# Compact row maxima, a third residual buffer, and ternary masks on GpSimd in a two-layer transformer kernel

## The diff under test

The maxima take 32 columns in place of 512, so one transpose replaces four and the eviction covers 32 partitions of 128 columns. `xW` has three buffers (`MID`). The third ternary weight `t3` is loaded by ScalarE's queue during the last batch's `output` and no longer at the start of `prep`. The masks "below the lower threshold" are written by GpSimd (`q_neg`), between its other preparation; VectorE combines them as before. The order of the preparation is changed: ScalarE sums absolute values before it rounds the layer-1 weights, VectorE sums `t3` first and makes the thresholds earlier.

```diff
-        xW = [sb(f"xW{i}", NT * D) for i in range(2)]
+        xW = [sb(f"xW{i}", NT * D) for i in range(MID)]          # MID = 3
...
-            nmx = sb("nmx", 4 * P, F32, inner)
-            nmT = sb("nmT", 4 * P, F32R, inner)
+            nmx = sb("nmx", HEADS * NT, F32, inner)
+            nmT = sb("nmT", P, F32R, inner)
...
+        def max_col(h, kg):
+            return (h * KV + kg) * NT
...
+        def tern_part(j, i):
+            w, src = (w3q, t3) if j == 2 else (w12q, t12)
+            c = slice(i * 512, (i + 1) * 512) if j == 2 else slice(j * TW + i * 512, j * TW + (i + 1) * 512)
+            return w[:, c], src[:, c]
...
             def mid_out(b):
                 sp.wait_ge(o_xs, b + 1)
-                sp.dma_start(xs_b[b], v2(xW[b % 2], NT)).then_inc(xs_out[b % 2], 16)
-                if b + 2 < BATCHES:
-                    sp.wait_ge(xs_out[b % 2], 16 * (b // 2 + 1))
-                    sp.dma_start(v2(xW[b % 2], NT), x_b[b + 2]).then_inc(xw_in[b % 2], 16)
+                sp.dma_start(xs_b[b], v2(xW[b % MID], NT)).then_inc(xs_out[b % MID], 16)
+                if b + MID < BATCHES:
+                    sp.wait_ge(xs_out[b % MID], 16 * (b // MID + 1))
+                    sp.dma_start(v2(xW[b % MID], NT), x_b[b + MID]).then_inc(xw_in[b % MID], 16)
...
 # GpSimd, prep (after the five row_e products)
-                for i in range(4):
+
+                def part_lo(i):
                     c = slice(i * 512, (i + 1) * 512)
                     pool.wait_ge(q_hi, i + 1)
                     ops.tensor_tensor(wb_lo[:, c], wb_raw[:, c], wb_hi[:, c].bitcast(F32), ALU.subtract).then_inc(q_lo, 1)
-                    yield
+
+                part_lo(0)
+                yield
+                for n in range(9):
+                    j, i = n // 3, n % 3
+                    if i == 0:
+                        pool.wait_ge(q_thr, 1)
+                    w, src = tern_part(j, i)
+                    ops.tensor_scalar(w, src, thr[:, 3 + j:4 + j], None, ALU.is_lt).then_inc(q_neg, 1)
+                    yield
+                    if n in (0, 2, 4):
+                        part_lo(n // 2 + 1)
+                        yield
...
 # ScalarE, attend
-                take(bS[0], nmT[:, :], a_nm, b + 1, a_nmT)
+                take(bS[0][0:HEADS * NT, 0:P], nmT[0:HEADS * NT, :], a_nm, b + 1, a_nmT)
...
-                    act.dma_start(max_row(h).bitcast(F32), nmT[64 * h:64 * h + 4, :].bitcast(F32)).then_inc(nm_in, 16)
+                    act.dma_start(max_row(h).bitcast(F32), nmT[max_col(h, 0):max_col(h + 1, 0), :].bitcast(F32)).then_inc(nm_in, 16)
...
 # ScalarE, output (new) and prep (removed)
+                if b == BATCHES - 1:
+                    act.dma_start(t3[:, :], tern3).then_inc(c_in["b3"], 16)
...
-                act.dma_start(t3[:, :], tern3).then_inc(c_in["b3"], 16)
...
 # VectorE, prep: the absolute sums of t3 now come first, then the gates, then (moved forward) the thresholds
+                dve.wait_ge(q_tot, 1)
+                sums = thr[:, 0:3]
+                link(ops.tensor_reduce(sums, bG[1][:, 0:6].rearrange("p (j i) -> p j i", i=2), AX.X, ALU.add))
+                link(ops.tensor_scalar(sums, sums, 1.0 / (FFN_HID * D), QUANT_EPS, ALU.mult, ALU.add))
+                link(ops.tensor_scalar(thr[:, 3:6], sums, -0.5, None, ALU.mult))
+                ops.tensor_scalar(sums, sums, 0.5, None, ALU.mult).then_inc(q_thr, 1)
...
-                        link(ops.tensor_scalar(w[:, c], src[:, c], thr[:, 3 + j:4 + j], None, ALU.is_lt))
-                        ops.scalar_tensor_tensor(out=w[:, c], in0=src[:, c], scalar=thr[:, j:j + 1], in1=w[:, c].bitcast(F32),
-                                                 op0=ALU.is_gt, op1=ALU.subtract).then_inc(q_w, 1)
...
+                    dve.wait_ge(q_neg, n + 1)
+                    ops.scalar_tensor_tensor(out=w, in0=src, scalar=thr[:, j:j + 1], in1=w.bitcast(F32),
+                                             op0=ALU.is_gt, op1=ALU.subtract).then_inc(q_w, 1)
...
 # TensorE, attend, and prep
-                for i in range(4):
-                    ins = tr(bS[0][:, i * P:(i + 1) * P], nmx[:, i * P:(i + 1) * P])
-                ins.then_inc(a_nm, 1)
+                tr(bS[0][0:HEADS * NT, 0:P], nmx[:, :]).then_inc(a_nm, 1)
...
-                for _ in range(9):
+                for _ in range(5):
                     yield
                 pe.wait_ge(q_abs_act, 4)
```

More of the change, by code:

```diff
@@ L66 @@
 TW = KD * FPAD
-LATE = 27968
+LATE = 27968 - 512
 TILES_AT = 2 * W_A + 4 * NT * D + 3 * SHID + 4 * 3 * P
@@ L79 @@
 AHEAD = 3
+MID = 3
 DRAIN = {
@@ L211, in build @@
             vv = [sb(f"vv{i}", NT * KV * 32, F32, inner) for i in range(2)]
-            nmx = sb("nmx", 4 * P, F32, inner)
-            nmT = sb("nmT", 4 * P, F32R, inner)
+            nmx = sb("nmx", HEADS * NT, F32, inner)
+            nmT = sb("nmT", P, F32R, inner)
+            sb("to_probs", 8 * P - HEADS * NT - P - NT * D, F32, inner)
             pT = [sb(f"pT{i}", 2 * 512, F32, inner) for i in range(3)]
@@ L266, in build @@
         block = ctx.enter_context(nc.Block())
-        xl_in, xw_in, xs_out = (ring(n, 2) for n in ("xl_in", "xw_in", "xs_out"))
+        xl_in, xw_in, xs_out = ring("xl_in", 2), ring("xw_in", MID), ring("xs_out", MID)
         c_in = {n: sem(f"{n}_in") for n in ("ident", "rope", "shared", "b1", "b2", "b3", "b4")}
         e_in, qkv_in = ring("e_in", E_LOADS), ring("qkv_in", KD)
-        setup, setup_r, bias_r, nm_in = sem("setup"), sem("setup_r"), sem("bias_r"), sem("nm_in")
+        setup, setup_r, nm_in = sem("setup"), sem("setup_r"), sem("nm_in")
         wa_rest_lo = sem("wa_rest_lo")
@@ L285, in build @@
         scat, h_out, id_zero, ix_in = ring("scat", 2), sem("h_out"), sem("id_zero"), ring("ix_in", 4)
-        m_tab, m_pick, m_rows = sem("m_tab"), sem("m_pick"), sem("m_rows")
+        m_tab, m_pick = sem("m_tab"), sem("m_pick")
         m_in, m_out = ring("m_in", 4), ring("m_out", 4)
         m_ps, m_hi, m_lo, m_up, m_th, m_hid, m_dn, m_y = (sem(f"m_{n}") for n in ("ps", "hi", "lo", "up", "th", "hid", "dn", "y"))
-        q_abs_act, q_abs_dve, q_tot, q_thr, q_w, q_hi, q_lo = (sem(f"q_{n}") for n in ("abs_act", "abs_dve", "tot", "thr", "w", "hi", "lo"))
-        w_gate = sem("w_gate")
+        q_abs_act, q_abs_dve, q_tot, q_thr, q_neg, q_w, q_hi, q_lo = (sem(f"q_{n}") for n in ("abs_act", "abs_dve", "tot", "thr", "neg", "w", "hi", "lo"))
+        prep_dve = sem("prep_dve")
+        GATES, ROW_NUMBERS, BIASES = TOPK, TOPK + 1, TOPK + 2
         xb_in, gat, o_out = ring("xb_in", 4), ring("gat", 2), ring("o_out", 4)
@@ L445, in _ @@
             sp.dma_start(id_d.rearrange("(p n) o -> p (n o)", p=P), pT[0][:, 0:ROWS // P].bitcast(U32)).then_inc(id_zero, 16)
-            for b in range(2):
+            for b in range(MID):
                 sp.dma_start(v2(xW[b], NT), x_b[b]).then_inc(xw_in[b], 16)
@@ L705, in _ @@
             pool.wait_ge(m_dn, NTILE)
-            pool.wait_ge(m_rows, 1)
+            pool.wait_ge(prep_dve, ROW_NUMBERS)
             for i in range(4):
@@ L903, in prep @@
                 act.dma_start(br_f[:, :], brows).then_inc(c_in["b4"], 16)
-                act.dma_start(t3[:, :], tern3).then_inc(c_in["b3"], 16)
-                act.wait_ge(c_in["b1"], 16)
-                for i in range(4):
-                    c = slice(i * 512, (i + 1) * 512)
-                    ops.activation(wb_hi[:, c], wb_raw[:, c], ACT.Copy).then_inc(q_hi, 1)
-                    yield
                 act.wait_ge(c_in["b2"], 16)
@@ L915, in prep @@
                         yield
+                act.wait_ge(c_in["b1"], 16)
+                for i in range(4):
+                    c = slice(i * 512, (i + 1) * 512)
+                    ops.activation(wb_hi[:, c], wb_raw[:, c], ACT.Copy).then_inc(q_hi, 1)
+                    yield
                 act.wait_ge(c_in["b4"], 32)
@@ L1064, in maxima @@
                 a, g, h = u // 4, u // 2 % 2, u % 2
-                dst = nmx[:, g * 2 * P:(g + 1) * 2 * P].rearrange("p (st h n) -> p h st n", st=NT, h=2)[:, h, :, a]
+                c = max_col(h, 2 * a + g)
+                dst = nmx[:, c:c + NT]
                 dve.wait_ge(a_sc1, at(b, 16, u + 1))
@@ L1096, in output @@
             def output(b):
-                x = xW[b % 2]
-                dve.wait_ge(xw_in[b % 2], 16 * (b // 2 + 1))
+                x = xW[b % MID]
+                dve.wait_ge(xw_in[b % MID], 16 * (b // MID + 1))
                 dve.wait_ge(o_wo, b + 1)
@@ L1227, in prep @@
                 n = BATCHES * TOPK * NT
+                dve.wait_ge(c_in["b3"], 16)
+                for i in range(2):
+                    c = slice(i * FPAD, (i + 1) * FPAD)
+                    ops.tensor_reduce(asum[:, 4 + i:5 + i], t3[:, c], AX.X, ALU.add, apply_absolute_value=True).then_inc(q_abs_dve, 1)
+                    yield
                 dve.wait_ge(r_wsel, BATCHES)
@@ L1236, in prep @@
                 for k in range(TOPK):
```

(34 more changed lines are left out.)

## The computation

```
x = x + attention(layernorm(x))              # 16 heads of 16, 8 key/value heads, RoPE, softmax
x = x + experts(layernorm(x))                # top 2 of 8 experts per token, plus the shared expert
x = x + linear_attention(layernorm(x))       # A = sum(normalised K * V); Y = A * Q; Y @ W_out.T + b + X
x = x + ternary_ffn(layernorm(x))

def quantize(w):                             # the three weights of the last step, 704 x 256 each
    gamma = mean(abs(w))
    return clip(round(w / (gamma + 1e-8)), -1, 1)     # here: (w > gamma/2) - (w < -gamma/2)
```

## Where the time went without the edit

| what | before |
| --- | --- |
| time, median of 3 (lowest to highest) | 668.01 us (665.16 to 668.89) |
| profiled execution: its own time, its span | 663.46 us, 661.7 us |
| mean granted TensorE clock | 0.938 of full speed |
| busy share: TensorE, VectorE, ScalarE, GpSimd | 77%, 63%, 42%, 42% |
| chain that ended last: TensorE, VectorE, ScalarE, DMA | 50%, 24%, 11%, 6% |
| VectorE idle until a load of `xW` landed | 8.3 us, once |
| eviction `nmT` (ScalarE, 128x512) | 0.60 us, 8 times |
| transposes of `nmx` (TensorE) | 32, 0.27 us each, overlapped |
| gather of a tile's rows, issued by GpSimd | 0.96 us each, 39 times |

### Its profile

One profiled execution on the slowest core, in us unless ns is written; L12 is line 12 of the kernel. 1 busy time (PEld: TensorE's weight loads), 2 busy tenths in 40 slices (PEclk: granted clock), 3 DMA queues, 4 the chain that ended last, 5 costly groups with the idle time before them and its releaser, 6 DMA issues.

```text
span 661.7 us, 10483 instructions
## 1 busy us (share of the span) xinstructions
PE 512.7 (77%) x3562; PEld 414.3 (63%) x3562; DVE 417.6 (63%) x1057; ACT 277.8 (42%) x587; POOL 281.2 (42%) x385
## 2 busy tenths in 40 slices
PE   3657698888888888887758788894377889988866
PEld 2434456556564756565558788784266778877765
DVE  4643647667685757567346756794466778776643
ACT  2526463736456463724523346642023233333322
POOL 4355524626264554503224646521675554423200
PEclk9677989999999999988997999999598999999998
DMA  8600010101001010100431356234311101100000
GB/s 306 279 2 16 3 33 1 49 17 49 18 13 38 1 49 1 49 3 1 165 115 41 112 121 196 89 88 137 128 40 32 49 11 39 49 17 17 1 17 32
DMA packets 31636, 40.09 MB, mean 61 GB/s; under 512 B 9664, under 2 KB 27584, under 8 KB 30688
## 3 DMA queue, kind: packets, MB, share of 16 engines
q1 hardware_dynamic: 26304, 25.83, 11.8%
q0 software_dynamic: 4432, 9.33, 5.3%
q10 hardware_dynamic: 848, 4.26, 1.7%
HBM read 27.25 MB, written 12.03 MB: 59 GB/s over the span
## 4 chain that ended last, share of the span: by engine, by line
PE 50%; DVE 24%; ACT 11%; DMA 6%; issue 4%; POOL 2%; ACTq 1%; SPq 0%; another core or an unknown queue 0%; DVEq 0%; POOLq 0%
PE bank_p L1377 4%; DVE nmx L1067 4%; PE bank_c L1478 3%; PE bank_s L1377 3%; ACT pT L839 3%; PE bank_s L1509 3%; PE bank_c L1459 3%; PE bank_g L1381 3%; PE bank_p L1381 2%; PE bank_g L1383 2%; PE bank_g L1382 2%; PE bank_p L1382 2%; PE bank_p L1383 2%; PE bank_p L1755 2%; PE bank_p L1756 2%
## 5 line engine op out<-in xcount | busy, mean ns | idle before, releaser
L839 ACT ACTIVATE pT<-bank_s 128x512 f32<-128x512 f32 x128 | 69.5, 596 | 39.7 <-PE bank_s L1509 38.8
L1067 DVE TENSOR_REDUCE nmx<-bank_c 128x2 f32<-128x512 f32 x70 | 48.1, 687 | 30.3 <-PE bank_c L1478 25.4
L662 POOL DMA_INDIRECT xt<-h_rows,tb_x x39 | 37.6, 965 | 44.1 <-PE bank_s L1377 21.2
L552 POOL TENSOR_TENSOR rt<-raw,rope_sb 128x384 f32<-128x384 f32 x14 | 14.0, 997 | 85.0 <-ACT raw L771 65.5
L1478 PE MATMUL bank_c<-kT,qT 64*128 64x256 f32 x140 | 35.7, 336 | 14.8 <-DVE nmx L1067 13.6
L1509 PE MATMUL bank_s<-qT,kT 64*128 64x512 f32 x128 | 36.4, 512 | 10.8 <-ACT pT L839 6.8
L702 POOL DMA_INDIRECT yg<-y_rows,row x32 | 31.2, 976 | 28.8 <-DMA y_rows<-yt 20.1
L1067 DVE TENSOR_REDUCE nmx<-bank_s 128x2 f32<-128x512 f32 x53 | 34.4, 684 | 13.8 <-PE bank_s L1478 9.0
L1478 PEld LDWEIGHTS bank_c<-kT,qT 64*128 64x128 f32 x140 | 21.5, 191 | 34.4 <-DVE nmx L1067 27.3
L989 DVE TENSOR_TENSOR mh_lo<-bank_s,mh_hi 128x512 fp32r<-128x512 f32 (+1 forms) x42 | 27.1, 646 | 16.1 <-ACT mh_hi L759 16.0
L1459 PE MATMUL bank_c<-pT,vv 128*32 128x256 f32 x512 | 35.5, 396 | 1.4 <-ACT pT L839 1.2
(11 more groups left out here) (300 smaller groups left out, 1777.7 us busy)
## 6 DMA issues: line engine op xcount, KB each, us to landing
y_rows<-yt SPq DMA_DIRECT2D x39, 128.0 KB, 2.0
we_raw<-in_w_e SPq DMA_DIRECT2D x4, 1216.0 KB, 12.2
xL<-in_x SPq DMA_DIRECT2D x8, 256.0 KB, 3.0
xW<-in_x SPq DMA_DIRECT2D x8, 256.0 KB, 2.7
h_rows<-hB SPq DMA_DIRECT2D x8, 256.0 KB
x_mid<-xW SPq DMA_DIRECT2D x8, 256.0 KB, 2.2
xB<-x_mid SPq DMA_DIRECT2D x8, 256.0 KB, 4.3
out_y<-xB SPq DMA_DIRECT2D x8, 256.0 KB, 2.1
```

The source lines that it names most:

```text
L839: ops.activation(probs(a, h, tc), bS[h], ACT.Exp).then_inc(a_exp, 1)
L1067: ops.tensor_reduce(dst, first_bank(b, u).rearrange("p (st n) -> p st n", st=NT), AX.X, ALU.max, negate=True).then_inc(a_max, 1)
```

## Timing with the edit

New time over old: 0.9852, so faster.

The kernel after takes 656.55 us (median of 4 runs, 653.86 to 658.52) against 666.81 us for the kernel before beside it: a ratio of 0.9852, 95% interval 0.9815 to 0.9889, so 10 us or 1.5% faster. Executions more than 1.5% above the fastest of their kernel are left out, which are two of the nine with the masks back on VectorE. The profiled execution after took 656.21 us, with a span of 654.4 us and a mean granted clock of 0.936; the one of before took 663.46 us, 3 us under its median, so the two traces lie only 7.3 us apart.

The account below looks back on a forecast made before the run. Where TensorE runs expert tiles beside the last attention batch and weight preparation, the kernel waits in three places. Gains of 6 (third buffer), 2.0 (early load), 1.5 (masks) and 1.5 us (maxima) sum to 11: 668 to 657 us, range 650 to 664.

Parts of the forecast that it names:

- The main cause of the gain: Last batch's residual add: a third buffer issues its load a batch earlier, moving router and scatter forward, counted as 6 us.
- the other 5 us of the sum: Weight preparation and attention: 2.0 us for the third weight's load, 1.5 us for GpSimd's masks, 1.5 us for compact maxima.
- The third weight's early load: Weight preparation: the weight arrives before it is needed, so VectorE's 2.0 us of idle before the absolute sums go.
- another term: Third buffer at the last residual add: 6 us taken of 8, as the third weight's load delays small row-number loads.
- The masks on GpSimd: From 433 to 454 us: nine masks leave VectorE, some 4 us; TensorE's work leaves 2.2 us to win, 1.5 us counted.
- the price: Masks in the preparation's slots: up to about 1.3 us each on GpSimd, nearly filling a slot beside a 0.96 us gather.
- The compact maxima: Attention's eight batches: shorter transposes and 0.60 us eviction save perhaps 0.2 us each on the chain, 1.5 us counted.

## Review

### Why the prediction was right, and in which terms it was not

The forecast was 657 us, between 650 and 664 us; the kernel took 656.55 us. The main cause of the gain was named and sized rightly. Of the other 5 us of the sum no term is shown by itself; together these changes gave 3.8 us, probably in part by one that the sum left out, so that the total came out within a microsecond is partly luck.

**The main cause is the third residual buffer, worth 6.1 of the 10 us.** The prediction said that the last batch's residual add waited for a store and a reload of its buffer, and took 6 us for it. With the compact maxima alone the kernel took 665.68 us, a ratio of 0.999 to before; with the third buffer added, 658.41 us (0.9899). Taken out of the finished kernel, the buffer cost the same: 662.85 us (0.9943) in place of 656.55 us (0.9852). Each of the two differences, 6.1 us, carries 3 to 4 us of uncertainty, and both are clear of zero. VectorE's wait of 8 us at that add is there in each trace with two buffers and in none with three. It pays because TensorE's order is fixed: the next transposes, the router and the scatter stand behind the add, and the last tiles behind the scatter. The prediction took 6 in place of 8 us because the third weight's early load would delay the way to the tiles; the traces agree there, as the buffer brought the last tile result forward by 8.0 us without that load and by 6.0 us with it. What the prediction didn't see is why the reload was late: the old residual lay ready from 306.26 us on, and its store waited until 340.77 us behind that of the first tile result in the sync engine's order. No run moved the store forward with two buffers, so whether a new order alone would have won the same stays open.

**The third weight's early load, forecast at 2 us, gives nothing that can be measured by itself.** The kernel before with that load alone took 665.46 us, a ratio of 1.0012 (0.9979 to 1.0045). The step that failed is that the end of one idle time was counted in full while the delay of the small loads was charged to another term. VectorE's 2.0 us of idle do go (the stretch from the first tile slot that needs the last scatter, called the slot below, to the last tile result shrinks from 69.3 to 67.3 us). But the load of 768 KB is moved to where the kernel fetches row numbers in small loads, and the distance from the last batch's residual add to the slot grows from 40.95 to 43.2 us. With three buffers that distance was 38.6 us without the early load and 43.2 us in the finished kernel; with the load some 40 us later it was 39.5 us, though that kernel was no faster (659.41 us, 0.9872). The first of these small loads on the chain of waits shows the delay: it took 5.56 to 5.82 us in the four kernels without the early load and 6.58 to 7.16 us in the four with it. Start us and us, first with the third buffer and the old preparation:

```profile
346.71 5.56 DMA tb_x<-row_ids
```

and then in the finished kernel:

```profile
347.12 7.16 DMA tb_x<-row_ids
```

In the finished kernel the wait also leaves TensorE idle (6.34 us busy from 350 to 360 us, 8.26 us with the third buffer and the old preparation), and its granted clock is 0.86 in the next 10 us, where it is 1.00 in the other; a clock below 1.00 means that part of the stretch ran at 1.2 in place of 2.4 GHz. In both kernels with two buffers and the early load it is 0.83 there. One trace stands apart: with the masks back on VectorE and the early load the small load took 7.13 us, but the clock stayed at 1.00 from 340 to 370 us and the distance was 40.9 us, between the 38.6 and 43.2 us. So delay and clock seem to make up the loss together; no run parts them.

**The masks on GpSimd, forecast at 1.5 us, aren't shown to pay.** The step that failed is the price: a mask was taken to cost GpSimd at most 1.3 us, like its subtraction of the same size, and VectorE nothing. It took 1.55 to 1.96 us, and five of VectorE's nine combinations (the instructions that complete the masks) grew from 0.75 us to between 1.14 and 2.25 us. From 418.06 to 436.97 us seven slots, of one tile each, took 2.70 us each, against the 2.40 us for which VectorE bound them before; the three behind them, where GpSimd had run ahead, took 1.97 us each, so that the ten together took 24.8 us, and 24.9 us in the kernel before (thresholds included). The timeline of VectorE in the kernel after shows the stretching (start us, us):

```profile
428.85 1.15 DVE L1303 SCALAR_TENSOR_TENSOR w12q<-t,thr,w12q 128x512 fp32r<-128x512 f32 x1
...
431.13 2.25 DVE L1303 SCALAR_TENSOR_TENSOR w12q<-t,thr,w12q 128x512 fp32r<-128x512 f32 x1
```

and GpSimd at the same time:

```profile
428.75 1.58 POOL L712 TENSOR_SCALAR w12q<-t,thr 128x512 fp32r<-128x512 f32 x1
...
431.53 1.30 POOL L703 TENSOR_TENSOR wb_lo<-wb_raw,wb_hi 128x512 fp32r<-128x512 f32 x1
```

The longest combinations, 1.63 and 2.25 us, ran beside GpSimd's subtractions, and each ended 0.55 or 0.56 us after its subtraction. With the masks back on VectorE the one combination beside a subtraction took 2.06 us and also ended 0.56 us after it; the other eight took 0.75 us. So the longest stretches go with where the subtractions fall, not with the masks. The Trainium skill's page "GPSIMD Engine Reference", section 1 Specifications, lists GpSimd's interfaces to SBUF, the on-chip memory, as shared with VectorE, with contention for VectorE instructions that have two SBUF inputs. The combination is one, and the trace agrees where it stretches, though three of the nine ran in 0.74 us with a mask under way on GpSimd for all or part of that time. With the masks back on VectorE the kernel took 656.49 us (0.9867, 0.9826 to 0.9907), no measurable difference, and the stretch from the slot to the last tile result 64.6 in place of 65.4 us. The uncertainty, nearly 4 us, doesn't exclude the forecast 1.5 us.

**The order of the preparation was left out of the sum, and it seems to carry what the masks and the early load did not.** Between the kernel before with the early load (67.3 us from slot to last tile result) and the finished one with masks on VectorE (64.6 us) the preparation differs by its order alone: 2.7 us. That is read from two traces, and no run had the order by itself; traces with the same preparation agree within 0.7 us there (68.6 to 69.3 us with the old one, 65.4 to 65.6 us with the changed one). In times, the finished kernel with two buffers measured 0.9943 (0.9911 to 0.9975), 3.8 us for all but the third buffer, where the terms for maxima, load and masks had summed to 5 us.

**The compact maxima, forecast at 1.5 us, gave 0.7 us with an interval that holds zero** (665.68 us, 0.9959 to 1.0021) and holds the forecast too. The eviction fell by 0.34 us as expected, but after eight batches the last one starts only 0.5 us earlier (298.8 in place of 299.3 us), no more than traces differ: it came at 299.5 us in another kernel with the old maxima and at 299.6 us in another with the compact ones. So the term that counted the shortened steps in full isn't borne out; what else sets the pace there wasn't measured. What the compact maxima do is free 864 columns of memory, of which the third buffer takes 512.

### What to carry to other kernels

A buffer that is stored and reloaded for use two steps later costs little in the steady state, and can cost most where the steady state ends and the issuing queue has other work in front of the store: here under 0.1 us from the last write to the store's issue in the fifth batch, 34.5 us in the sixth. Look for one long idle time that a load ends, ahead of a chain that runs to the end, and follow it back to the order of the queue before a buffer is spent on it. Before an early load is counted as a gain, see what small loads stand where it goes; a wait may only change its place. And work that is moved to an idle engine is to be priced on that engine, with what its neighbour loses.

### What was not expected of the hardware

In the second batch, at two neighbouring places of its program, ScalarE waited for a release that the trace calls remote: 5.3 and 1.9 us with the third buffer and the old preparation, 3.2 us in the finished kernel, 8.4 us with the masks back on VectorE, 9.0 us with the third weight's load later (in that one the DMA engines' busy share was 0.00 from 141 to 149 us). None of the four kernels with two buffers shows such a wait on ScalarE. From the longest, as the trace lists its waits (us in total, times, longest):

```profile
ACT r_e L895 <- remote: 9.0, 1, 9.0
```

The last eviction of the maxima came at 298.8 to 299.6 us with two buffers and at 300.9, 301.3, 304.5 and 307.9 us with three, mostly in the order of these waits, so part of what the third buffer won was lost there. In the two kernels with the longest waits the granted clock from 120 to 160 us was 0.91 in place of 1.00. In the longest, ScalarE's instruction started at 149.28 us, though the TensorE products into the bank that it reads had ended by 143.75 us. What releases ScalarE there stays open; no run was made for it, and with one profile for each kernel it isn't known how much it changes from run to run.
